# Second norm and router of a vision tower: one program block in place of two

## What was changed

The block of the second norm goes, and its work enters the router's block. Both now step by 1536 columns, four spans of 384.

- Centring is one float32 product per span on `resid` itself, in place of a split and two fp32r products on tiles of 512.
- The variance is a column-tiled product, like the logits: each span's mean of squares lands in 32 partitions, for all of its 384 columns. So the root and the reciprocal are taken on 128 x 384 values a step, and not on 128 x 12, and the transpose to rows is not there any more.
- VectorE splits the reciprocals into a high part, GpSimd makes the low one, and two selecting fp32r products of 384 columns per span spread them.
- VectorE centres and squares spans 1, 3, 5 and 7 by itself; ScalarE does the others.
- The order on each engine is written out, so that roots of two steps stand together, and sigmoids of two steps nearly so. Logits, affinities, gates and counts have one PSUM buffer each, in place of two.
- The weights' two loads start at the start of this block, as they did in the norm's block before. Their split on ScalarE and GpSimd is spread over the steps.

```diff
-        select = sb("select", [D, 12, D])
-        mean_col = sb("mean_col", [D, 1])
+        select = sb("select", [D, 4, D], F32R)
+        mean_cols = sb("mean_cols", [D, 32])
...
-        norm_stage(nc, "norm2", resid, xn, centre, mean_col, select, eye, eps,
-                   [(gu_raw[:, :, :], egu_t), (down_raw[:, :, :], ed_t)])
...
+            SPANS, BLOCKS = 4, 3
+            STEPS = XSTEPS
+            N = STEPS * SPANS
+            Q = XT // 128
...
+            BY_VECTOR = (1, 3, 5, 7)
+            sq = sb4("sq2", [D, SPANS, XC])
+            std = sb4("std", [128, 2, XC])
+            inv_std = sb4("inv_std2", [128, 2, XC])
+            inv_hi = sb4("inv_hi", [128, 2, XC], F32R)
+            inv_lo = sb4("inv_lo", [128, 2, XC], F32R)
...
+            cen_ps = ctx.enter_context(nc.psum_tensor("cen2_ps", [D, 2, 512], F32))
+            inv_ps = ctx.enter_context(nc.psum_tensor("inv2_ps", [D, 2, 512], F32))
+            var_ps = ctx.enter_context(nc.psum_tensor("var2_ps", [128, 512], F32))
+            logit_ps = ctx.enter_context(nc.psum_tensor("logit_ps", [128, 512], F32))
+            aff_ps = ctx.enter_context(nc.psum_tensor("aff_ps", [128, 512], F32))
+            gate_ps = ctx.enter_context(nc.psum_tensor("gate_ps", [128, 512], F32))
...
+                def centring(n):
+                    if n >= 2:
+                        squared_after(pe, n - 2)
+                    pe.matmul(cen_ps[:, n % 2, 0:XC], centre[:, :].bitcast(F32), resid[:, span(n)],
+                              start=True, stop=True).then_inc(centred, 1)
+
+                def variance(i):
+                    after(pe, std_ready, i)
+                    for c in range(SPANS):
+                        squared_after(pe, i * SPANS + c)
+                        mm = pe.matmul(var_ps[32 * c:32 * c + 32, 0:XC], mean_cols[:, :], sq[:, c, :],
+                                       start=True, stop=True)
+                    mm.then_inc(var_ready, 1)
+
+                def spreading(i):
+                    pe.wait_ge(inv_split, i + 1)
+                    if i % 2 == 0:
+                        after(pe, counted, i)
+                    for c in range(SPANS):
+                        n = i * SPANS + c
+                        after(pe, normed, n - 1)
+                        pe.matmul(inv_ps[:, n % 2, 0:XC], select[:, c, :], inv_hi[:, i % 2, :], start=True, stop=False)
+                        pe.matmul(inv_ps[:, n % 2, 0:XC], select[:, c, :], inv_lo[:, i % 2, :],
+                                  start=False, stop=True).then_inc(spread, 1)
...
                 def logits(i):
-                    after(pe, aff_t_ready, i - 1)
+                    after(pe, aff_t_ready, i)
+                    if i == 0:
+                        pe.wait_ge(wide_ready, 1)
                     for c in range(SPANS):
-                        mm = pe.matmul(logit_ps[32 * c:32 * c + 32, i % 2, 0:XC], gw_wide[:, :],
-                                       xn[:, i * XT + c * XC:i * XT + (c + 1) * XC], start=True, stop=True)
+                        pe.wait_ge(normed, i * SPANS + c + 1)
+                        mm = pe.matmul(logit_ps[32 * c:32 * c + 32, 0:XC], gw_wide[:, :], xn[:, span(i * SPANS + c)],
+                                       start=True, stop=True)
                     mm.then_inc(logits_ready, 1)
...
+                for n in range(0, 6):
+                    centring(n)
+                variance(0)
+                for n in range(6, 8):
+                    centring(n)
+                spreading(0)
+                variance(1)
                 logits(0)
+                for n in range(8, 10):
+                    centring(n)
+                turn_affinities(0)
+                spreading(1)
                 logits(1)
-                turn_affinities(0)
+                for n in range(10, 12):
+                    centring(n)
+                variance(2)
+                count(0)
                 turn_affinities(1)
-                for i in range(STEPS):
-                    if i + 2 < STEPS:
-                        logits(i + 2)
-                    turn_gates(i)
-                    if i + 2 < STEPS:
-                        turn_affinities(i + 2)
+                for n in range(12, 14):
+                    centring(n)
+                turn_gates(0)
+                for n in range(14, 16):
+                    centring(n)
+                variance(3)
+                for n in range(16, 18):
+                    centring(n)
+                count(1)
+                turn_gates(1)
+                for g in (2, 4):
+                    spreading(g)
+                    spreading(g + 1)
+                    logits(g)
+                    if g == 2:
+                        for n in range(18, 20):
+                            centring(n)
+                        variance(4)
+                    turn_affinities(g)
+                    logits(g + 1)
+                    if g == 2:
+                        for n in range(20, 24):
+                            centring(n)
+                    count(g)
+                    turn_affinities(g + 1)
+                    if g == 2:
+                        variance(5)
+                    turn_gates(g)
+                    count(g + 1)
+                    turn_gates(g + 1)
...
+                def tiles(lo, hi):
+                    for n in range(lo, hi):
+                        if n in BY_VECTOR:
+                            continue
+                        act.wait_ge(centred, n + 1)
+                        after(act, var_ready, n // SPANS)
+                        act.activation(sq[:, n % SPANS, :], cen_ps[:, n % 2, 0:XC], ACT.Square)
+                        act.activation(xn[:, span(n)], cen_ps[:, n % 2, 0:XC], ACT.Copy).then_inc(squared_s, 1)
+
+                def root(i):
+                    act.wait_ge(var_ready, i + 1)
+                    after(act, inv_std_ready, i - 1)
+                    act.activation(std[:, i % 2, :], var_ps[:, 0:XC], ACT.Sqrt, bias=eps[:, 0:1]).then_inc(std_ready, 1)
...
+                tiles(0, 6)
+                root(0)
+                tiles(6, 8)
+                root(1)
                 affinities(0)
+                tiles(8, 12)
                 affinities(1)
-                for c in range(len(CHUNKS) - 1):
-                    high_weights(c)
-                for i in range(STEPS):
-                    if i + 2 < STEPS:
-                        affinities(i + 2)
-                    store_gates(i)
+                tiles(12, 14)
+                store_gates(0)
+                tiles(14, 16)
+                root(2)
+                root(3)
+                high_weights(0)
+                store_gates(1)
+                tiles(16, 18)
+                affinities(2)
+                tiles(18, 20)
+                affinities(3)
+                tiles(20, 24)
+                root(4)
+                root(5)
+                high_weights(1)
+                store_gates(2)
+                store_gates(3)
+                affinities(4)
+                high_weights(2)
+                affinities(5)
+                high_weights(3)
+                store_gates(4)
+                store_gates(5)
...
+                def low_part(i):
+                    pool.wait_ge(inv_high, i + 1)
+                    after(pool, spread, (i - 1) * SPANS)
+                    pool.tensor_tensor(inv_lo[:, i % 2, :], inv_std[:, i % 2, :], inv_hi[:, i % 2, :].bitcast(F32),
+                                       ALU.subtract).then_inc(inv_split, 1)
...
+                low_part(0)
+                low_part(1)
+                gates_of(0)
+                gates_of(1)
+                low_part(2)
+                low_part(3)
+                low_weights(0, 4)
+                gates_of(2)
+                low_weights(4, 6)
+                gates_of(3)
+                low_part(4)
+                low_part(5)
+                low_weights(6, 12)
+                gates_of(4)
+                low_weights(12, NE)
+                gates_of(5)
...
+                def tile(n):
+                    dve.wait_ge(centred, n + 1)
+                    dve.tensor_copy(xn[:, span(n)], cen_ps[:, n % 2, 0:XC]).then_inc(copied_v, 1)
+                    after(dve, var_ready, n // SPANS)
+                    dve.wait_ge(copied_v, BY_VECTOR.index(n) + 1)
+                    dve.tensor_tensor(sq[:, n % SPANS, :], xn[:, span(n)], xn[:, span(n)], ALU.mult).then_inc(squared_v, 1)
+
+                def inverse(i):
+                    dve.wait_ge(std_ready, i + 1)
+                    after(dve, inv_split, i - 1)
+                    dve.reciprocal(inv_std[:, i % 2, :], std[:, i % 2, :]).then_inc(inv_std_ready, 1)
+                    dve.wait_ge(inv_std_ready, i + 1)
+                    after(dve, spread, (i - 1) * SPANS)
+                    dve.tensor_scalar(inv_hi[:, i % 2, :], inv_std[:, i % 2, :], 1.0, None,
+                                      ALU.mult).then_inc(inv_high, 1)
+
+                def scale(i):
```

(154 more changed lines are left out.)

## What the kernel has to compute

```python
h = tok(x)                                       # 64 images, 144 tokens each, D = 128: 9216 columns
h = h + attn(layernorm(h), ...)
h = h + ffn(layernorm(h), gate_w, expert_bias, shared_gate_up, shared_down, expert_gate_up, expert_down)

def layernorm(x, eps=1e-05):
    m = mean(x, -1); v = var(x, -1)
    return (x - m) / sqrt(v + eps)

def ffn(xf, ...):                                # 16 experts, top 3, float32 throughout
    shared_out = swiglu(xf @ shared_gate_up.T) @ shared_down.T
    affinity = sigmoid(xf @ gate_w.T)
    _, sel = top_k(affinity + expert_bias, 3)
    sel_aff = take_along_axis(affinity, sel, axis=1)
    gating = sel_aff / (sel_aff.sum(-1, keepdims=True) + 1e-09)
    return shared_out + sum(gating * expert_out(sel))
```

## Baseline

| what | value |
|---|---|
| timed, median of three | 1003.92 us |
| the profiled execution | 1003.2 us, its span 1001.4 us |
| busy over the span | PE 92%, DVE 68%, ACT 65%, POOL 65% |
| stretch 520 to 530 us | PE 6.88, DVE 3.82, ACT 4.54 us busy; granted clock 0.63 |
| stretch 540 to 550 us | PE 10.00, DVE 5.67, ACT 5.22 us busy; granted clock 1.00 |
| stretch 560 to 570 us | PE 9.23, DVE 3.08, ACT 3.59 us busy; granted clock 1.00 |
| stretch 580 to 600 us | PE 11.72, DVE 19.11, ACT 7.49 us busy; granted clock 0.60 |
| stretch 600 to 620 us | PE 7.61, DVE 13.38, ACT 3.60 us busy; granted clock 0.50 |

### One profiled run, no edit

How to read it: one execution, slowest core, us unless ns; L and a number is a source line. 1 busy time by engine, 2 the same in 40 slices (tenths; PEclk the granted TensorE clock), 3 DMA queues, 4 the chain that set the end, 5 groups by cost and what they waited for, 6 DMA issues and landing times. The chain is left out here.

```text
span 1001.4 us, 24488 instructions
## 1 busy us (share of the span) xinstructions
PE 923.8 (92%) x6928; PEld 837.8 (84%) x6928; DVE 679.2 (68%) x2493; ACT 648.4 (65%) x2228; POOL 651.0 (65%) x660
## 2 busy tenths in 40 slices
PE   5999969999999999999969965999998998999997
PEld 4888848999999999999959824898998988989987
DVE  1555557777777777777744486778676775777766
ACT  1333349999988999989944342575665765756655
POOL 1444448778888778887755265677685775766665
PEclk9999979999999999999987965999999999999999
DMA  9777224343333344333311002232332322323322
GB/s 338 251 237 242 95 75 142 109 128 133 118 109 109 112 130 135 112 109 109 109 57 79 1 13 76 98 126 99 129 128 93 122 108 97 127 101 125 128 101 93
DMA packets 30634, 120.21 MB, mean 120 GB/s; under 512 B 3578, under 2 KB 15098, under 8 KB 26106
## 3 DMA queue, kind: packets, MB, share of 16 engines
q1 hardware_dynamic: 28440, 113.05, 32.8%
q10 hardware_dynamic: 2018, 5.13, 1.3%
HBM read 112.56 MB, written 5.60 MB: 118 GB/s over the span
## 5 line engine op out<-in xcount | busy, mean ns | idle before, releaser
L1245 POOL TENSOR_TENSOR hidden_lo<-hidden,hidden_hi 128x384 fp32r<-128x384 f32 x216 | 239.1, 1107 | 115.7 <-ACT hidden_hi L1356 114.1
L753 ACT ACTIVATE probs<-probs,neg_max 128x144 f32<-128x144 f32 x576 | 230.9, 405 | 3.0 <-DVE neg_max L849 2.8
L1414 DVE TENSOR_TENSOR silu<-silu,gates 128x384 f32<-128x384 f32 x192 | 127.5, 664 | 90.9 <-ACT silu L1342 59.1
L1342 ACT ACTIVATE silu<-g_ps 128x384 f32<-128x384 f32 x216 | 105.3, 487 | 83.7 <-PE g_ps L1284 82.0
L1356 ACT ACTIVATE hidden_hi<-hidden 128x384 fp32r<-128x384 f32 x216 | 113.3, 524 | 62.3 <-DVE hidden L1385 55.3
L655 PEld LDWEIGHTS attn_ps<-k_sb,y 128*128 128x128 f32 x1024 | 136.5, 191 | 6.6
L655 PE MATMUL attn_ps<-k_sb,y 128*128 128x144 f32 x1024 | 141.8, 287 | 0.0
L589 POOL TENSOR_TENSOR probs<-probs,inv_sum 128x1152 f32<-128x1152 f32 x64 | 135.3, 2114 | 0.0
L849 DVE CUSTOM_DVE_ANT_0 probs<-attn_ps,bias 128x144 f32<-128x144 f32 x512 | 126.6, 299 | 9.0 <-PE attn_ps L655 6.9
L1385 DVE TENSOR_TENSOR hidden<-silu,u_ps 128x384 f32<-128x384 f32 x216 | 119.5, 553 | 14.4 <-PE u_ps L1284 2.6
L753 ACT ACTIVATION_READ_ACCUMULATOR probs<-probs,neg_max 128x1 f32 x576 | 110.3, 192 | 0.0
(11 more groups left out here) (177 smaller groups left out, 2142.2 us busy)
## 6 DMA issues: line engine op xcount, KB each, us to landing
bias<-cb_dram SPq DMA_DIRECT2D x32, 1152.0 KB
gates<-gates_dram SPq DMA_DIRECT2D x48, 768.0 KB, 4.0
patches<-xp SPq DMA_DIRECT2D x32, 858.0 KB, 4.5
bias_rest<-cb_dram SPq DMA_DIRECT2D x64, 72.0 KB
out<-resid ACTq DMA_DIRECT2D x6, 768.0 KB, 3.7
gu_raw<-egu_t SPq DMA_DIRECT2D x1, 2176.0 KB, 8.2
down_raw<-ed_t SPq DMA_DIRECT2D x1, 1088.0 KB, 10.4
cb_dram<-cb_sb SPq DMA_DIRECT2D x64, 4.5 KB
```

Source lines behind the costliest of these rows:

```text
L753: a = act.activation(probs[:, par, m, t, :], probs[:, par, m, t, :], ACT.Exp, bias=neg_max[:, par, m, t:t + 1], scale=-1.0, accum_out=row_ ...
L1245: pool.tensor_tensor(hidden_lo[:, s, :], hidden[:, s % 2, :], hidden_hi[:, s, :].bitcast(F32), ALU.subtract).then_inc(hidden_split, 1)
L1414: dve.tensor_tensor(silu[:, s % 2, :], silu[:, s % 2, :], gates[:, bass.ds(b + s * XC, XC)], ALU.mult).then_inc(gates_free if last else ga ...
```

## Timing with the edit

The edit cost 0.85% of the run time.

| | before | after |
|---|---|---|
| timed, median of 14 runs each | 1004.7 us (1002.09 to 1007.28) | 1013.22 us (1008.17 to 1016.05) |
| the profiled execution, its span | 1003.2 us, 1001.4 us | 1012.67 us, 1010.9 us |
| norm and router, to the experts' first memset | 94.6 us | 99.4 us |
| the experts' stage, from that memset to the end | 386.9 us | 392.8 us |

The kernel became slower. The ratio of the times is 1.0085, with a 95% interval of 1.0071 to 1.01, which is 8.5 us. The two parts of the table are read between three rows of the trace: VectorE's last addition of the attention (519.85 us before, 518.75 us after), GpSimd's first memset of the experts' stage, and the end of the span.

A forecast was written before the change was run, and what follows sets the result against it. VectorE was taken to bound the merged norm and router: 67 us of work plus 24 us of waits against 87 us before, so the stage ends about 4 us later. Forecast 1008 us, in a range of 995 to 1018.

The forecast's parts named there:

- the sum: Norm and router: 67 us of VectorE work and 24 us of waits, against 87 us before, so about 4 us later.
- What bounds the stage: Before, TensorE and the step chain set the norm, VectorE the router; merged, VectorE's work and waits set the end.
- The long reciprocal: VectorE, merged block: 384 elements a step at about 6.7 ns each, 2.7 us each, 16 us for six.
- The rival: VectorE's long reciprocal costs 0.5 us, six give back 13 us, time 995 us; faster by over 0.5% had 0.22.
- The start: Start of merged block: six full float32 centrings and the variance ahead of the first root cost about 9 us.
- the four copied and squared spans: VectorE, merged block: copying and squaring four spans takes 4.5 us of its 67 us of work.
- The first chain from high part to spread: Merged block: the first high-low-spread chain of the reciprocals makes VectorE wait 2 us.
- the affinities of step 2: Router part: turned only after centrings 18, 19 and a variance, a wait of 4 us.
- those of step 4: Router part: the affinities of step 4 wait 2 us.
- The second sigmoid and the roots of steps 2 and 3: Merged block: sigmoid waits for centrings 10 and 11, the roots behind the first gates; 5 us together.
- The pace set by the spreads: Merged block: pacing by the spreads of the reciprocals adds 2 us of waits.
- The rows of 0.85 and 1.51 us: TensorE: read as one column-tiled product's time, 1.51 us at the low clock, not 0.85.

## Review

### Why the range held and half the reasoning missed

The change made the kernel 8.5 us slower (ratio 1.0085, 1.0071 to 1.01). The prediction was 1008 us, in a range of 995 to 1018, slower at 0.42 as the likeliest of the three. The time after was 1013.2 us, inside the range and on the side that was given the best chance, but twice as far from before as the sum said.

**The main cause of the slowdown is where TensorE's instructions of the experts' stage came to lie; the work of the new norm and router is the smaller part.** The change left that stage's code alone but took about 361 instructions out of TensorE's program ahead of it. With a never-taken branch of about as many instructions put in front of the experts, the changed kernel took 1007.4 us and not 1013.1, 5.7 us less (4.7 us by the ratios to the kernel before). What was left of the loss was 2.6 us (0.2 to 5). With such a branch of about 151 instructions, the kernel before rose from 1004.9 to 1012.1 us (ratio 1.0062, 1.004 to 1.0083), and TensorE paused at the four places of the changed kernel. In the first traces TensorE paused twice before, for 6.6 us, and four times after, for 12.4 us, and the experts' stage grew from 386.9 to 392.8 us. Every one of these pauses stands before expert 8's unit, the only one that lies behind four skipped bodies in a row, about 320 instructions; the shift decides in which of the six steps it pauses.

The Trainium skill, Runtime: NRT & Kernel Launch, section "Instruction fetch mechanics", says that instructions are brought in by blocks of 16 KiB or 256 instructions, one after another, and that a taken branch whose target is outside the blocks at hand has to wait for its block. The traces agree as far as they can show it: the pauses stand behind the longest run of skipped bodies, an instruction packet of about 16 KB (the profile of before has 1.18 MB in 72 packets of that queue) moves in or just ahead of each, as some 30 of them do in the whole stage, and a shift of the program moves the pauses. 151 and 361 add up to twice 256, give or take a few instructions by how the ends of blocks are counted, and the kernels shifted by the one or the other pause at the same four places. That the pause is the fetch itself is the page's mechanism; no view here names it.

**Step by step.**

- *What bounds the stage, and the sum for VectorE.* The prediction gave VectorE 67 us of work in the new stage and 24 us of waits, 91 us in all, and so an end 4 us later. From the first centring product to VectorE's last pick, 519.6 to 611.9 us of the trace, the stage took 92.3 us, with 63.9 us of work and 28.4 us of idle time. From the end of the attention to the experts it grew from 94.6 to 99.4 us in the first traces. By the timed runs, with the experts' code put back in place, it costs 2.6 us (0.2 to 5). That VectorE's work and waits set the stage held; that their sum came out so near is in part luck, as its terms missed both ways. The growth in the traces is no better known than that: the old norm and router took 99.7 us in the second trace of their code, and the new ones 98.6 and 98.4 us in two further traces.
- *The long reciprocal.* Estimated at 2.7 us from two short ones of 207 and 227 ns, it took 2.54 us, six times. With 48 values a step in place of 384 the kernel took 1004.1 us, 9.0 us less, so the reciprocal is on the path. Against that stands what the merged stage saves: with those short reciprocals it took 89.9 us, 4.7 us less than the two blocks in the first trace of before. The rival, that a long reciprocal costs little more than a plain pass, is out.
- *The waits.* The start was put at 9 us of waiting, with the four copied and squared spans as work besides. The first reciprocal did begin 10.4 us after the block's first product, but VectorE worked for 5.3 us of them, so only 5.1 us were waits and this term was counted twice in part. The first chain from high part to spread was put at 2 us and took 2.24; the affinities of step 2 at 4 us and took 4.19; those of step 4 at 2 us and took 2.33. The second sigmoid and the roots of steps 2 and 3 were put at 5 us together and took 1.72 and 1.23: this term was too large. The pace set by the spreads was put at 2 us and was about 4.5 us, the 9.1 us of waits for it less the first of each group (2.24, 1.19 and 1.19): this one was too small. With the low part left out the stage fell by 3.3 us.
- *Two readings that carried no term of the sum.* The rows of 0.85 and 1.51 us were taken for one column-tiled product; each is a row of eight, the products of four spans. And the new stage has 246 weight loads where the two blocks had 420, so the merge took 41% of them away and not most.
- *The step that failed* is one that was not written down: that the time outside the rewritten stage stays as it was. The sum ended with the stage's end and carried its 4 us to the end of the kernel. The experts' stage took 5.9 us more in the trace, and the never-taken branch took 5.7 us back. The pauses stood in the trace of before, 2.99 and 3.65 us with the releaser "issue", but they were not asked about, as their stage was not in the diff.

### What to carry to other kernels

When a kernel has branches with large bodies, every edit ahead of them moves their instructions and can move the time by several microseconds with no change in their work: compare the later stages of the two traces for idle time before the first instruction behind a branch, and check with a never-taken branch as padding before the edit is judged. VectorE's reciprocal took 227 ns on 12 elements a partition and 2538 ns on 384, so price it by its elements and not by its count of instructions: turning values so that a partition holds few of them can be worth a transpose and its waits. When an edit merges two stages, set what it gains against every operation whose free size it widens.

### What the runs showed that was not expected

- Code that is never carried out changed the time by 5.7 us (88 products in the changed kernel) and by 6.2 us the other way (37 products in the kernel before).
- A pause costs more than its idle time. In the kernel after, TensorE's products of 384 columns took 0.33 to 0.34 us at the high clock ahead of the pause at 642 us, and 0.52 us behind it, as the granted clock fell from 1.00 to 0.5, that is to 1.2 GHz, and came back about 3.5 us later.
- The reciprocal of 48 elements took 440 ns and that of 384 elements 2538 ns, so 2098 / 336 = 6.2 ns an element. A copy took 174 ns for 16 elements and 558 ns for 384, about 1.0 ns an element (the short one reads SBUF and the long one PSUM). The Trainium skill, VectorE: DVE Perf Modes, section "First, the fixed hardware budget", says that the reciprocal is an iterative divide with a repeat count of 8. The rows here agree in that it costs more than a plain pass: about six times a copy's element.
- The two old blocks of norm and router took 94.6 us in one trace and 99.7 us in another, with the same instructions and a granted clock of 1.00 and 0.67 between 560 and 570 us. So one pair of traces can't settle a difference of 5 us in this stage. That the clock is the cause of this difference is likely and not shown.
